# Five graph-attention layers on one core: head probabilities turned by a transposing DMA, the values' low part made by GpSimd, and new orders of the steps

**Profile.** The page is one execution under the profiler, slowest core; times in us unless marked ns, Lnnn a source line. Parts: engine busy times, 40 slices in busy tenths (PEclk is TensorE's granted clock), DMA queues, the critical chain, the costliest instruction groups (busy, mean ns, idle before and its releaser), DMA issues.

```text
span 1612.7 us, 36999 instructions
## 1 busy us (share of the span) xinstructions
PE 1493.7 (93%) x12857; PEld 1400.7 (87%) x13024; DVE 1298.9 (81%) x3283; ACT 998.2 (62%) x2369; POOL 963.4 (60%) x935
## 2 busy tenths in 40 slices
PE   6689999899998999899998999989998999999875
PEld 5579989898998989899898989989898998989865
DVE  4558888788988888798887889878887888888855
ACT  0285857567584766748575684847667585765832
POOL 0174757567575666657665665756665586666643
PEclk7899999999999999999999999999999999999987
DMA  5142214031320413123040312204031230403100
GB/s 159 34 112 68 65 35 111 15 93 41 85 61 28 110 30 86 42 77 69 30 116 9 99 41 77 69 28 106 21 99 42 57 89 28 105 21 73 41 14 13
DMA packets 69540, 100.79 MB, mean 62 GB/s; under 512 B 10336, under 2 KB 40672, under 8 KB 69344
## 3 DMA queue, kind: packets, MB, share of 16 engines
q1 hardware_dynamic: 69344, 98.23, 24.1%
HBM read 22.69 MB, written 8.39 MB: 19 GB/s over the span
## 4 chain that ended last, share of the span: by engine, by line
PE 72%; DVE 16%; issue 6%; POOL 2%; ACT 2%; SPq 1%; DMA 1%; DVEq 0%; POOLq 0%; ACTq 0%
PE bank L397 16%; PE bank L398 14%; PE bank L399 14%; PE bank L433 4%; PE bank L470 4%; PE bank L512 3%; PE bank L484 3%; PE bank L526 2%; DVE stats L835 2%; PE bank L531 2%; PE bank L549 2%; DVE bank L827 2%; PE bank L510 2%; DVE y L852 2%; DVE head_out L865 1%
## 5 line engine op out<-in xcount | busy, mean ns | idle before, releaser
L958 POOL TENSOR_TENSOR rstd<-var_eps,half 128x2 f32<-128x2 f32 x160 | 111.8, 698 | 361.5 <-DVE var_eps L846 358.6
L617 ACT ACTIVATE shifted<-mask,head_max 128x256 bf16<-128x256 bf16 x512 | 231.2, 514 | 43.5 <-DVE head_max L859 43.5
L952 POOL TENSOR_TENSOR ht_lo<-prob,ht_hi 128x512 f16<-128x512 f32 x128 | 149.5, 1174 | 129.4 <-ACT prob L628 129.4
L917 POOL TENSOR_TENSOR xres<-xres,row_b 128x512 f32<-128x512 f32 x160 | 205.8, 1286 | 12.5
L915 POOL TENSOR_TENSOR xres<-y,row_g 128x512 f32<-128x512 f32 x160 | 205.4, 1284 | 4.9 <-POOL xres L909 3.5
L859 DVE TENSOR_REDUCE head_max<-bank 128x2 f32<-128x512 f32 x256 | 172.0, 682 | 32.8 <-PE bank L512 32.5
L627 ACT ACTIVATE ht_hi<-bank 128x512 f16<-128x512 f32 x256 | 153.1, 598 | 67.1 <-PE bank L531 66.2
L602 ACT ACTIVATE prob<-bank,neg_max 128x256 f32<-128x256 f32 x256 | 118.7, 471 | 105.4 <-DVE neg_max L789 105.4
L852 DVE TENSOR_SCALAR y<-bank,mean_var,rstd 128x256 f32<-128x256 f32 x320 | 155.8, 537 | 22.8 <-POOL rstd L958 22.5
L563 ACT ACTIVATE xt_hi<-bank 128x512 fp32r<-128x512 f32 x160 | 94.0, 598 | 124.2 <-PE bank L433 112.9
L397 PE MATMUL bank<-v,xt_hi 128*128 128x256 f32 x512 | 154.3, 301 | 13.1 <-DVE xt_lo L803 13.1
(11 more groups left out here) (162 smaller groups left out, 5309.0 us busy)
## 6 DMA issues: line engine op xcount, KB each, us to landing
stack<-parts SPq DMA_DIRECT2D x512, 128.0 KB, 2.3
xin<-in_x SPq DMA_DIRECT2D x32, 256.0 KB, 2.8
adj_sb<-in_adj SPq DMA_DIRECT2D x32, 256.0 KB, 2.9
out<-xres SPq DMA_DIRECT2D x32, 256.0 KB, 2.2
xt<-in_weights SPq DMA_DIRECT2D x15, 256.0 KB, 2.8
row_g<-in_rows SPq DMA_DIRECT2D x5, 128.0 KB, 3.1
row_b<-in_rows SPq DMA_DIRECT2D x5, 128.0 KB, 3.1
o<-in_weights SPq DMA_DIRECT2D x1, 256.0 KB, 4.4
```

The costliest lines, as they stand in the source:

```text
L617: a = act.activation(shifted[s][:, r % 2, c, :], mask[s][:, c, :], ACT.Identity, bias=head_max[s][:, r, c:c + 1])
L917: pool.tensor_tensor(xres[s][:, :, :], xres[s][:, :, :], wide(f"b{l - 1}"), ALU.add).then_inc(res_made[s], 1)
L952: pool.tensor_tensor(ht_lo[s][:, r % 2], ht[s][r % 2][:, :, :], ht_hi[s][:, r % 2], ALU.subtract).then_inc(head_lo[s], 1)
```

**Old kernel.**

| What | Value |
|---|---|
| time, median of 3 runs | 1613.55 us |
| profiled execution: own time / span in the trace | 1614.51 / 1612.7 us |
| TensorE (PE) busy | 1493.7 us, 93% of the span |
| VectorE (DVE) busy | 1298.9 us, 81% |
| ScalarE (ACT) busy | 998.2 us, 62% |
| GpSimd (POOL) busy | 963.4 us, 60% |
| chain that ended last, by engine | PE 72%, DVE 16%, issue 6%, POOL 2%, ACT 2% |
| DMA, hardware queue | 98.23 MB, 24.1% of 16 engines' span |

**Computes.**

```python
# x: (32, 256, 256) f32, adj: (32, 256, 256) int32
# layers 0 and 4 (one head)
sc = where(adj == 0, -inf, (x @ Wq) @ (x @ Wk).T * scale)
x = layer_norm(x + softmax(sc) @ (x @ Wv) @ Wo + bo) * gamma + beta
# layer 1 (eight heads of 32)
q, k, v = (x @ Wq + bq), (x @ Wk + bk), (x @ Wv + bv)       # each split into 8 heads
attn = softmax(where(adj == 0, -inf, einsum('bnhd,bmhd->bhnm', q, k) * scale))
x = layer_norm(einsum('bhnm,bmhd->bnhd', attn, v).reshape(b, n, d) @ Wo + bo + x) * gamma + beta
# layers 2 and 3 (one head, queries and keys of 128 features)
attn = where(adj == 0, 0, softmax(where(adj == 0, -1e10, q @ k.T / SCALE)))
x = layer_norm(x + (attn @ x) @ Wc.T) * g + b
```

**Change tried.** Layer 1's heads no longer have their scores made a second time. ScalarE evaluates the exponentials from the first scores, with the keys along the free dimension, in 16 bits (`p16`, the high part) and in 32 bits (`p32`), a half of the rows at a time because the maximum is now a per-partition bias. GpSimd writes the low part next to the high part, and a transposing DMA on SyncE's queue turns both (`flip`, 128 x 1024 elements of 16 bits a head, 256 KB, 256 of them). `head_output` reads the turned tile and accumulates in the other bank. A head's scores now wait for the exponentials of the head before. In layers 0, 2, 3 and 4 ScalarE copies the values a second time at 32 bits (`v_full`), and GpSimd subtracts the high part from this copy; VectorE did this out of the bank. All five lists of steps are new; in them all of layer 1's heads of the young pair lie in its own half-turn. In the setup two semaphores are merged with others.

```diff
 ORDERS = {
     "PE": steps_of("""
-y0 turn 0, o0 head_output 5, o1 head_output 4, y1 turn 0, o1 head_exp 5, o1 head_score 7, o0 head_exp 7
-o0 head_output 6, o1 head_exp 6, y0 values 0, o1 head_output 5, o0 head_output 7, o1 head_exp 7
...
+y0 turn 0, o1 probs 1, y1 turn 0, o0 probs 1, o1 attend 1, o0 attend 1, y0 project 0, y0 values 0, y1 project 0
+y1 values 0, y0 score 0, o0 turn 2, y1 score 0, o0 project 2, y0 probs 0, o0 values 2, y1 probs 0, y0 attend 0
...
+y1 head_output 6, o0 attend 4, y1 head_output 7, o1 probs 4, y0 head_output 7, o1 attend 4
...
     "SP": steps_of("""
-y0 load 0, y0 stack 0, y0 stack 1, y1 load 0, y1 stack 0, y1 stack 1, y0 stack 2, y1 stack 2, y0 stack 3
-y1 stack 3, o0 store 0, o1 store 0
+y1 load 0, y0 stack 0, y1 stack 0, y1 stack 1, y0 stack 1, y0 stack 2, y0 flip 0, y1 flip 0, y0 flip 1
+y1 stack 2, y1 flip 1, y0 flip 2, y0 stack 3, y1 flip 2, y0 flip 3, y1 flip 3, y0 flip 4, y1 stack 3, y1 flip 4
+y0 flip 5, y1 flip 5, y0 load 0, y1 flip 6, y0 flip 6, y1 flip 7, y0 flip 7, o0 store 0, o1 store 0
...
         def by_part(s):
 
-            return bank[s][0][:, 0:C * 3 * (HD + 1)].rearrange("p (c n) -> p c n", c=C)
+            return bank[s][1][:, 0:C * 3 * (HD + 1)].rearrange("p (c n) -> p c n", c=C)
...
+            def flip(s, i, r):
+                u = use(s, i)
+                sp.wait_ge(head_lo[s], u * HEADS + r + 1)
+                sp.sem_inc(flip_asked, 1)
+                sp.dma_start_transpose(p16_t[s][:, r % 2].rearrange("p c l k q -> p (c l k) q"),
+                                       p16[s][:, r % 2].rearrange("p c l n -> p (c l n)")).then_inc(flipped[s][r % 2], 16)
...
             def head_score(s, i, r):
...
-                if r == 1 or r == 2:
-                    pe.wait_ge(head_maxed[s], u * HEADS + r)
-                if r >= 3:
-                    pe.wait_ge(head_read[s], u * HEADS + r - 2)
+                if r >= 1:
+                    pe.wait_ge(head_exp[s], u * HEADS + r)
...
-            def head_exp_t(s, i, r):
...
-                for k in range(C):
-                    kk = slice(k * P, (k + 1) * P)
-                    pe.matmul(dst[:, k, :], stack[s][:, q % 2, 1, r % 2, kk], stack[s][:, q % 2, 0, r % 2, :],
-                              start=(k == 0), stop=False)
-                for k in range(C):
-                    kk = slice(k * P, (k + 1) * P)
-                    for c in range(C):
-                        mm = pe.matmul(dst[:, k, c * P:(c + 1) * P], shifted[s][:, r % 2, c, kk], identb[:, :],
-                                       start=False, stop=(k == C - 1 and c == C - 1))
-                mm.then_inc(scored_t[s], 1)
...
             def head_output(s, i, r):
...
-                pe.wait_ge(head_lo[s], u * HEADS + r + 1)
+                pe.wait_ge(flipped[s][r % 2], u * 64 + 16 * (r // 2) + 16)
                 if r == 0:
                     pe.wait_ge(vc_made[s], 2 * u + 2)
-                if r + 2 < HEADS:
-                    pe.wait_ge(head_maxed[s], u * HEADS + r + 3)
                 else:
                     pe.wait_ge(head_read[s], u * HEADS + r)
...
-                        pe.matmul(dst[:, c, :], ht_hi[s][:, r % 2, k, q], right, start=(k == 0), stop=False)
-                        mm = pe.matmul(dst[:, c, HD + 1:], ht_lo[s][:, r % 2, k, q], right[:, HD + 1:],
+                        pe.matmul(dst[:, c, :], p16_t[s][:, r % 2, c, 0, k, :], right, start=(k == 0), stop=False)
+                        mm = pe.matmul(dst[:, c, HD + 1:], p16_t[s][:, r % 2, c, 1, k, :], right[:, HD + 1:],
                                        start=False, stop=(k == C - 1))
...
-                    act.activation(v[s][:, :, :], two(s, 0), ACT.Copy).then_inc(v_made[s], 1)
+                    act.activation(v[s][:, :, :], two(s, 0), ACT.Copy)
+                    act.activation(v_full[s][:, :, :], two(s, 0), ACT.Copy).then_inc(v_made[s], 1)
...
-            def shift(s, i, r):
+            def head_exp_of(s, i, r):
                 u = use(s, i)
                 act.wait_ge(head_maxed[s], u * HEADS + r + 1)
-                if r >= 2:
-                    act.wait_ge(scored_t[s], FIRST + u * HEADS + r - 1)
-                for c in range(C):
-                    a = act.activation(shifted[s][:, r % 2, c, :], mask[s][:, c, :], ACT.Identity,
-                                       bias=head_max[s][:, r, c:c + 1])
-                a.then_inc(shift_made[s], 1)
-
-            def head_exp_t(s, i, r):
-                u = use(s, i)
-                act.wait_ge(scored_t[s], FIRST + u * HEADS + r + 1)
+                if r == 1:
+                    act.wait_ge(vc_made[s], 2 * u + 2)
                 if r >= 2:
                     act.wait_ge(head_lo[s], u * HEADS + r - 1)
-                    act.wait_ge(head_done[s], u * HEADS + r - 1)
-                act.activation(ht_hi[s][:, r % 2], two(s, 1), ACT.Exp)
-                act.activation(ht[s][r % 2][:, :, :], two(s, 1), ACT.Exp).then_inc(head_exp[s], 1)
+                    act.wait_ge(flipped[s][r % 2], u * 64 + 16 * (r // 2))
+                for c in range(C):
+                    act.activation(p16[s][:, r % 2, c, 0, :], two(s, 0)[:, c, :], ACT.Exp, bias=head_max[s][:, r, c:c + 1])
+                for c in range(C):
+                    a = act.activation(p32[s][r % 2][:, c, :], two(s, 0)[:, c, :], ACT.Exp, bias=head_max[s][:, r, c:c + 1])
+                a.then_inc(head_exp[s], 1)
...
-            def split(s, i, l):
-
-                n = i * len(ONE_HEAD) + ONE_HEAD.index(l)
-                dve.wait_ge(scored[s], FIRST + n + 1)
-                dve.wait_ge(v_made[s], 2 * n + 1)
-                dve.tensor_tensor(v_lo[s][:, :, :], two(s, 0), v[s][:, :, :].bitcast(F32), ALU.subtract).then_inc(v_made[s], 1)
...
+            def split(s, i, l):
+                n = i * len(ONE_HEAD) + ONE_HEAD.index(l)
+                pool.wait_ge(scored[s], FIRST + n + 1)
+                pool.wait_ge(v_made[s], 2 * n + 1)
+                pool.tensor_tensor(v_lo[s][:, :, :], v_full[s][:, :, :], v[s][:, :, :].bitcast(F32),
+                                   ALU.subtract).then_inc(v_made[s], 1)
...
-                pool.tensor_tensor(ht_lo[s][:, r % 2], ht[s][r % 2][:, :, :], ht_hi[s][:, r % 2],
+                pool.tensor_tensor(p16[s][:, r % 2, :, 1, :], p32[s][r % 2][:, :, :], p16[s][:, r % 2, :, 0, :],
                                    ALU.subtract).then_inc(head_lo[s], 1)
```

More of the change, by code:

```diff
@@ L54 @@
     "PE": steps_of("""
-y0 turn 0, o0 head_output 5, o1 head_output 4, y1 turn 0, o1 head_exp 5, o1 head_score 7, o0 head_exp 7
-o0 head_output 6, o1 head_exp 6, y0 values 0, o1 head_output 5, o0 head_output 7, o1 head_exp 7
-o1 head_output 6, y0 project 0, y1 project 0, o0 probs 1, o1 head_output 7, y0 score 0, o0 attend 1, o1 probs 1
-y1 score 0, y0 probs 0, o1 attend 1, o0 turn 2, y1 values 0, y0 attend 0, o0 project 2, y1 probs 0, o0 values 2
-y1 attend 0, o1 turn 2, y0 turn 1, o0 score 2, o1 project 2, y0 project 1, o1 values 2, o0 probs 2, o1 score 2
@@ new lines @@
+y1 values 0, y0 score 0, o0 turn 2, y1 score 0, o0 project 2, y0 probs 0, o0 values 2, y1 probs 0, y0 attend 0
+o1 turn 2, o0 score 2, y1 attend 0, o1 project 2, o1 values 2, o0 probs 2, o1 score 2, y0 turn 1, y1 turn 1
+o0 attend 2, y0 project 1, y1 project 1, o1 probs 2, y0 values 1, o0 turn 3, y1 values 1, y0 head_score 0
+o1 attend 2, y1 head_score 0, o0 project 3, y0 head_score 1, o0 values 3, y1 head_score 1, o0 score 3
+y0 head_score 2, o0 probs 3, o1 turn 3, y1 head_score 2, y0 head_output 0, y1 head_output 0, o0 attend 3
@@ new lines @@
+o1 project 3, y0 head_score 3, o1 values 3, o1 score 3, o0 turn 4, y0 head_output 1, y1 head_score 3
+y0 head_score 4, y1 head_output 1, y0 head_output 2, o1 probs 3, y1 head_score 4, o0 project 4, y0 head_score 5
+y1 head_output 2, o1 attend 3, o0 values 4, y1 head_score 5, y0 head_output 3, y1 head_output 3, y0 head_score 6
+o0 score 4, y1 head_score 6, o1 turn 4, y0 head_output 4, y1 head_output 4, y0 head_score 7, o1 project 4
+y1 head_score 7, o1 values 4, y0 head_output 5, y1 head_output 5, o0 probs 4, o1 score 4, y0 head_output 6
@@ L86 @@
-o1 values 3, o0 inverse 4, o1 project 4, y1 head_score 5, o0 probs 4, o1 score 4, y0 head_output 4, o1 split 4
-o0 attend 4, o1 inverse 4, o0 stats 4, y1 head_output 3, o1 probs 4, y0 head_score 7, y1 head_score 6, o0 mean 4
-o1 attend 4, o1 stats 4, y1 head_output 4, o1 values 4, o1 mean 4, y0 head_output 5, o0 norm 4, o1 norm 4
+y0 turn 0, o0 attend 1, o0 values 2, y0 mask 0, y1 turn 0, y0 project 0, y1 mask 0, o0 stats 1, o0 mean 1
+y1 project 0, o0 norm 1, o1 probs 1, o1 attend 1, y0 score 0, o0 turn 2, y1 score 0, y0 inverse 0, o1 stats 1
@@ new lines @@
+o1 mean 1, o0 project 2, y0 probs 0, o1 norm 1, y1 inverse 0, y1 values 0, y1 probs 0, y0 attend 0, o0 values 3
+o1 turn 2, y0 stats 0, o0 score 2, o1 project 2, y1 attend 0, y0 mean 0, o0 inverse 2, y1 stats 0, y1 mean 0
```

(94 more changed lines are left out.)

1 line of the change is left out of this document (removed).

**After the run.** The kernel now needs 1.0% more time.

The changed kernel takes 1631.0 us, the median of 4 runs (1623.30 to 1633.53). The ratio to the kernel before is 1.0102, with a 95% interval of 1.0063 to 1.0142: slower by about 1%. The profiled execution took 1623.30 us, with a span of 1621.5 us. The forecast was 1437 us.

What follows compares the result with a forecast made beforehand. TensorE was taken to bound the kernel: busy time of about 1273 us with 119 us idle ends near 1392 us, and about 45 us for serial chains, close engine loads and fixed lists makes 1437 us; range 1375 to 1545 us.

Steps and rivals of the forecast that it cites:

- what the removed TensorE work was worth: TensorE: taking off second scores and shift, 117.6 + 103.0 = 220.6 us, lowers busy time from 1493.7 to about 1273 us.
- 45 us for longer chains: Whole kernel: about 45 us added for serial head chains, three engines within an eighth of one another, and fixed list orders.
- TensorE as the bound: After the change: TensorE stays first at about 1273 us busy, and keeping its 119 us idle ends near 1392 us.
- The second step that failed: Layer 1's turns: should be hidden, since a plain transfer of the same 256 KB lands in 2.8 us.
- more than 5 us each: SyncE's queue: sixteen turns in a half-turn of about 85 us leave each turn more than 5 us.
- The rival that it named: SyncE's queue: 256 turns of 7 us fill 1792 us, ending near 1800; slower by over 0.2% had chance 0.15.
- forecast 1211: VectorE's busy time: loses the values' split, 87.5 us, and comes to about 1211 us.
- GpSimd to 1126.7 (1115): GpSimd's busy time: gains 128 subtractions at about 1.2 us, 150 us, and comes to about 1115 us.
- ScalarE to 987.9 (1050): ScalarE's busy time: loses 231.2 us of shifts, gains 77 us of copies and 205 us of exponentials; about 1050 us.
- GpSimd follows closely: Engine loads: VectorE at about 1211 us and GpSimd at about 1115 us closely follow TensorE at about 1273 us.
- the wider exponentials: ScalarE, 256 heads: four halves of about 0.5 us replace two whole ones of 0.6, adding some 0.8 us each, 205 us.

**Why the prediction was wrong.**

**The main cause.** The transposing transfer cost about 71 us, which is more than all the rest of the change gained (about 53 us): with the 256 transfers left out the kernel took 1559.85 us (0.9671 of the kernel before), with them 1631.0 us (1.0102). The forecast of 1437 us was 176 us below the kernel before, with no term of its own for the transfer (it is one of the steps for which 45 us were added in all); of the 194 us that it missed, 71 are the transfer and 1559.85 - 1437 = 123 the rest of the change, which was put too high. The transfer stands in every head's chain, and its issue stands in the one list of SyncE that also issues the stacks, the transfers that lay out queries and keys for the next heads. With the transfers issued but TensorE not waiting for their data it took 1596.85 us, so at least about 30 of the 71 us are the wait for the data. How much of the other 40 is the issue in that list stays open, since the list of that run also had to wait for the turn before.

**The step that failed first: what the removed TensorE work was worth.** The forecast took the second scores' two groups of products, 117.6 + 103.0 = 220.6 us, off TensorE and let the whole of it shorten the time, less 45 us for longer chains. Both halves of that were wrong. A group's busy time is the time in which at least one of its products runs (not the sum over them, as is said ahead of the prediction: 512 products of 311 ns would make 159 us, and the group has 117.6). A product is drawn on after the next one has started, so neighbouring groups count the same time twice. In the timeline of TensorE in the kernel before, the two groups stand among their neighbours:

```profile
725.42 0.28 PE L398 MATMUL bank<-xt_lo,wh_qk 128*128 128x256 f32 x1
725.54 0.28 PE L399 MATMUL bank<-xt_hi,wl_qk 128*128 128x256 f32 x1
725.66 0.40 PE L526 MATMUL bank<-stack 128*128 128x256 f32 x2
725.90 0.40 PE L531 MATMUL bank<-identb,shifted 128*128 128x128 bf16 x4
726.16 0.58 PE L512 MATMUL bank<-stack 128*128 128x256 f32 x2
```

A product of 256 columns is drawn 0.28 us long, but the next one starts 0.12 us later. The second score of one head holds TensorE from 725.66 to 726.16, 0.50 us; 256 heads make 0.50 x 256 = 128 us, not 221. This is one head; over the 224 heads of which the trace holds all six products the median to the next start is 0.56 us, idle time taken out, which makes 143 us. The Trainium skill, "Perfetto Trace Analysis", in its opening note, says that matmul busy time is a bad measure because matmuls are pipelined; the trace agrees, 0.28 us drawn against 0.12 between starts. TensorE's busy time fell by 1493.7 - 1394.6 = 99 us; the lower clock after the change and the 167 products that are missing from the trace before (12857 of them beside 13024 weight loads) can make this fall smaller than the work removed.

The other half is that TensorE's work did not set the end by itself, though it was busy for 93% of the span. With 640 other products (in the steps that make the values, the low part of the input times the high part of the weights; 640 x 0.12 = 77 us by their starts) cut out of the kernel before, the time fell by 33 us, to 1578.44. At that rate of 0.43 the second scores were worth about 128 x 0.43 = 55 us (61 by the median), an estimate which takes it that they were worth as much as the products that were cut. The kernel without the transfers was 53 us faster than the kernel before. The agreement is not a proof: in those 53 us are also VectorE's lighter load, the moved subtraction and the new lists.

**After the change TensorE's work no longer sets the time.** The forecast kept TensorE as the bound, with 45 us for longer chains. The same cut of 77 us in the changed kernel gained nothing (1639.4 us, ratio 1.0174 with an interval of 1.0125 to 1.0223, against 1.0102 with 1.0063 to 1.0142). The cut kernel's granted clock was lower, but at nearly the same clock (0.947 and 0.951) the two still took the same time within 4 us. What fits is that each pair's chain through its half-turn paces, run by fixed in-order lists; no run changed the lists, so that part is argued. The steady half-turn stayed at 94 us (94.2 before, 94.0 after), came to (1392.4 - 120.9) / 14 = 90.8 us without the turns, and taking GpSimd's low-part subtraction out of each head's chain, with the turns in place, gained 35 us (1596.19 us).

**The second step that failed: the turn got no term of its own.** The forecast said that it should be hidden, and it sized the turn right, about 3 us (measured 3.3), and its room in the queue too, more than 5 us each. But it compared the transfer with the queue's capacity, not with the time a head waits: 4.9 us from the end of the low part to the start of the output in the chain, and a list that issues nothing else while it waits for the low parts (77.7 us in all). The rival that it named, a transfer of 7 us that fills the queue, did not happen.

**The first half-turn.** It grew from 62.2 to 83.1 us, 20.9 us, against 9.2 us less at the end; with the nearly unchanged steady pace (2.7 us less over fourteen half-turns) this makes the difference of the two profiled executions (spans of 1612.7 and 1621.5 us). The new lists put all eight heads of the young pair into it, while there is no old pair to fill the waits, and TensorE's granted clock from 100 to 250 us was 0.91, where it had been 1.00. Without the turns this half-turn took 73.5 us; with the transfers issued but TensorE not waiting for their data it took 83.5 us again. How much of the rest is the lists' doing wasn't tried.

**What held.** VectorE came to 1197.6 us (forecast 1211), GpSimd to 1126.7 (1115), ScalarE to 987.9 (1050). That GpSimd follows closely turned out not to matter by its load: without its 165 us of subtractions for the values the time was 1624.34 us, 7 us less, which is within the scatter of the runs. ScalarE's gain of busy time was oversized: the forecast gave the wider exponentials 205 us, and they took (216.9 + 219.0) - (153.1 + 154.9) = 128 us more.

**What to carry to other kernels.**

Size TensorE work by the distance between starts, not by the busy time of its groups, and test whether it sets the end by cutting products while all waits stay as they are: here 77 us of them gained 33 us in one kernel and nothing in the other. That a transfer has room in its queue does not make it free: count its full latency in the chain of the step that waits for it (4.9 us a head here), and look at what else is issued from the same in-order list. A short step inside a serial chain (1.2 us of GpSimd a head; leaving it out gained 35 us) can matter more than 165 us of the same engine's busy time outside it (7 us).

**What the runs showed of the hardware.**

A transposing transfer lands nearly as soon as a plain one (3.3 against 2.8 us for 256 KB; the plain one loads the input, the turn goes from one on-chip tile to another), but it takes the DMA engines longer for its bytes. The queue's packets took 0.241 x 1612.7 = 389 us for 98.23 MB before, and 0.488 x 1621.5 = 791 us for 165.37 MB after. The added 67.14 MB thus took 402 us, 167 GB/s against 253 GB/s, an estimate which takes it that the other transfers' packets took as long as before. The added packets are also smaller, 67.14 MB in 270336 of them or 248 bytes each, against 98.23 MB in 69344 or 1417 bytes; no run tells the turning from the packet size. The Trainium skill, "Advanced Engine Details and Errata", section X-Bar Transpose (TRN2), says that transposing transfers are as fast as regular ones; here they ran at about two thirds by that measure.

Less busy time of TensorE went with a lower granted clock: in the stretch from 250 to 635 us it was 1.00 at 353 us of busy time (turns left out), 0.98 at 345 us (the changed kernel) and 0.95 at 328 us (77 us of products cut from it). No run separates what the lower clock itself cost.
